# Group-norm statistics kept as per-channel columns instead of broadcast rows in a fused attention and covariance-gate kernel

**Profiler page.** One profiled execution on the slowest core, in us unless ns is written; L12 is line 12 of the kernel. 1 busy time (PEld: TensorE's weight loads), 2 busy tenths in 40 slices (PEclk: granted clock), 3 DMA queues, 4 the chain that ended last, 5 costly groups with the idle time before them and its releaser, 6 DMA issues.

```text
span 215.2 us, 3693 instructions; the slowest of 8 cores (211.7 to 215.2 us)
## 1 busy us (share of the span) xinstructions
PE 198.0 (92%) x1486; PEld 141.3 (66%) x1486; DVE 162.3 (75%) x278; ACT 94.4 (44%) x128; POOL 35.5 (16%) x44
## 2 busy tenths in 40 slices
PE   2599999899999859799999699999999999999994
PEld 2334434344445848454479588899988888888883
DVE  4469978999998984799984665486299999755553
ACT  2536736667732691398844767675440000000000
POOL 2000000000000101100001000000069999910000
PEclk9999999999999996999999999999999999999999
DMA  6999599999999994160987399899907899999955
GB/s 136 258 330 336 191 367 332 343 333 330 271 207 182 204 210 100 42 133 0 187 163 141 64 184 204 171 106 238 204 9 285 327 363 340 343 359 354 360 204 198
DMA packets 67505, 49.01 MB, mean 228 GB/s; under 512 B 60064, under 2 KB 60576, under 8 KB 65824
## 3 DMA queue, kind: packets, MB, share of 16 engines
q1 hardware_dynamic: 65472, 42.48, 77.4%
q10 hardware_dynamic: 2016, 6.29, 8.2%
HBM read 17.30 MB, written 16.78 MB: 158 GB/s over the span
## 4 chain that ended last, share of the span: by engine, by line
PE 54%; DVE 7%; ACT 3%; issue 1%; POOL 0%; DVEq 0%; ACTq 0%
PE TP L861 15%; PE G L861 9%; PE ROW L861 7%; PE X L861 4%; PE G L875 3%; PE MAT L861 2%; PE COL L883 2%; PE X L875 2%; PE G L990 2%; PE G L991 1%; PE ROW L889 1%; ACT parts L450 1%; PE X L981 1%; PE ROW L999 1%; DVE rest L698 1%
## 5 line engine op out<-in xcount | busy, mean ns | idle before, releaser
L936 PE MATMUL G<-parts 128*128 128x512 f16 x96 | 37.5, 391 | 3.1 <-DVE parts L578 3.0
L578 DVE TENSOR_TENSOR parts<-xs,parts 128x1024 f16<-128x1024 f32 x24 | 28.4, 1219 | 9.3 <-ACT parts L401 9.3
L401 ACT ACTIVATE parts<-xs 128x1024 f16<-128x1024 f32 x24 | 24.3, 1051 | 20.2 <-DMA xs<-in_x 20.2
L401 ACT ACTIVATE kept<-xs 128x1024 f16<-128x1024 f32 x28 | 28.8, 1050 | 7.8 <-DMA xs<-in_x 4.3
L937 PE MATMUL G<-parts 128*128 128x384 f16 x96 | 32.1, 334 | 0.0
L526 DVE TENSOR_TENSOR kept<-xs,kept 128x1024 f16<-128x1024 f32 x20 | 24.4, 1232 | 9.5 <-ACT kept L401 9.4
L936 PEld LDWEIGHTS G<-parts 128*128 128x128 f16 x96 | 9.5, 99 | 19.1 <-DVE parts L578 6.3
L861 PE MATMUL TP<-wsp,xs 128*128 128x256 f16 x168 | 20.3, 272 | 0.0
L395 POOL TENSOR_TENSOR xs<-xs,rest 128x512 f32<-128x512 f32 x12 | 15.6, 1303 | 27.6 <-DVE rest L804 27.6
L861 PE MATMUL G<-wf,xs 128*128 128x256 f16 x168 | 19.5, 273 | 0.0
L861 PEld LDWEIGHTS TP<-wsp,xs 128*128 128x128 f16 x168 | 16.4, 100 | 2.8 <-issue 0.4
(11 more groups left out here) (231 smaller groups left out, 325.6 us busy)
## 6 DMA issues: line engine op xcount, KB each, us to landing
xs<-in_x SPq DMA_DIRECT2D x13, 1024.0 KB, 21.0
out<-xs SPq DMA_DIRECT2D x19, 512.0 KB, 5.7
out<-xs ACTq DMA_DIRECT2D x10, 512.0 KB, 8.7
xs<-in_x SPq DMA_DIRECT2D x6, 512.0 KB, 9.1
out<-xs ACTq DMA_DIRECT2D x4, 256.0 KB, 2.4
out<-xs SPq DMA_DIRECT2D x2, 256.0 KB, 2.3
xs<-kept SPq DMA_TRANSPOSE x28, 4.9
kept<-in_L_conv_w SPq DMA_DIRECT2D x16, 16.0 KB, 1.7
```

Of the source, the lines that this page charges most:

```text
L401: copy = lambda o, i: nc.scalar.activation(o, i, ACT.Copy)
L578: tt(half_of(gr)[:, :, C:2 * C], x_g, half_of(gr)[:, :, 0:C], ALU.subtract).then_inc(l_done, 1)
L936: mm(G0[:, :], h[:, 0:P], h, **io)
```

**Old kernel.**

| | before |
|---|---|
| time, median of 3 runs | 218.63 us (218.07 to 220.27) |
| the profiled execution: its own time | 217.09 us |
| the profiled execution: span of its slowest core | 215.2 us |
| spans of the 8 cores | 212.7, 214.6, 211.7, 215.2, 212.6, 213.9, 212.7, 214.5 us |
| mean granted clock of the 8 cores | 1.000, 0.992, 1.000, 0.990, 1.000, 1.000, 1.000, 0.992 |
| busy on the slowest core | PE 198.0, DVE 162.3, ACT 94.4, POOL 35.5 us |

**Computes.**

```python
# layer 0: x = x + gamma * (q @ softmax(p p^T)) + q,  q = gn(x) as (positions, channels), p = q^T
s = einsum('bcn,bnd->bcd', p, q);  m = softmax(s, axis=-1)
out = gamma * (q @ m) + q
# layer 1: x = x + gate * gn(x)
cov = covariance of a 48 x 48 crop of gn(x)          # 256 x 256
y = mean over a row of sqrt(cov) by 5 Newton-Schulz steps
gate = sigmoid(conv(relu(conv(y, w1, b1)), w2, b2))  # on 1x1: only the centre taps count
gn(v) = (v - mean_group) / sqrt(var_group + 1e-5)
```

**Patch.** Both statistics are kept with one channel per partition. The channel sums come from products with a single column of ones; the diagonal of the Gram matrix is summed by the same operation that masks it; group means come from one product with a 128 x 128 matrix `gavg` that holds 1/(8*16384) inside each block of 8 channels. The two rows that centring needs are made on TensorE from `sbc` (the sums along the free axis) times identity and `gavg`; `dgr` is built on ScalarE. For the second statistic, four row products by `stat` and `onesf` become column products. `beta` is turned into a row by products as `alpha` is. Five of the eight R steps move behind the exponentials, and one S step from there to `w1`; the unused products (12 and 4) go.

```diff
-CHAIN = [("sums", "SS", GRAM_BANKS), ("asm", "RRRRRR", GRAM_BANKS), ("rank", "RRS", GRAM_BANKS),
+CHAIN = [("sums", "SS", GRAM_BANKS), ("asm", "RR", GRAM_BANKS), ("mid", "R", GRAM_BANKS),
+         ("rank", "RRRRR", GRAM_BANKS),
...
-CHAIN += [("w1", "EE", ROOT_BANKS), ("w2", "EE", ROOT_BANKS), ("gate", "EE", ROOT_BANKS), ("last", "E", ROOT_BANKS)]
+CHAIN += [("w1", "SEE", ROOT_BANKS), ("w2", "EE", ROOT_BANKS), ("gate", "EE", ROOT_BANKS), ("last", "E", ROOT_BANKS)]
...
+        ident_gavg, onesf = sb("ident_gavg", [P, 2 * P]), sb("onesf", [P, P])
+        ident, gavg = ident_gavg[:, 0:P], ident_gavg[:, P:2 * P]
...
+        sums_ps, mean_ps, sq_ps = (COL[:, C + KB * i:C + KB * (i + 1)] for i in (0, 2, 3))
+        mw_ysum_ps = COL[:, C + 4 * KB:C + 6 * KB].rearrange("p (k a) -> p k a", a=2)
+        q_ps, ymean_ps, ysq_ps = (ROW[:, 2 * KB + KB * i:3 * KB + KB * i] for i in (0, 2, 3))
...
+        def sum_and_mean_rows(a):
+
+            return ROW[:, :].rearrange("p (k a c) -> p a k c", k=KB, a=2)[:, a]
...
+            act.wait_ge(e["sums"], 1)
+            copy(mom[:, 0, :], sums_ps).then_inc(e["scol"], 1)
+            act.wait_ge(e["scol"], 1)
+            for k in range(KB):
+                last = nc.scalar.activation(sbc[:, k, :], onesf[:, :], ACT.Identity, scale=mom[:, 0, k:k + 1])
+            last.then_inc(e["sbc"], 1)
+
             act.wait_ge(l_done, GROUPS)
             act.wait_ge(e["fold_d"], 1)
             fill("asm")
+            act.wait_ge(e["r0"], 1)
+            for k in range(KB):
+                last = nc.scalar.activation(dgr[:, k, :], ident, ACT.Identity, scale=r0col[:, k:k + 1])
+            last.then_inc(e["dgr0"], 1)
+            fill("mid")
...
-            def column(dst, per_group):
-
-                pick = picks[:, turn[0]]
-                turn[0] = 1 - turn[0]
-                link(tt(pick, mask[:, :, :],
-                        per_group.rearrange("p (a g) -> p a g", a=1).broadcast_to([P, KB, NG]), ALU.mult))
-                return v.reduce_sum(dst, pick, AX.X)
...
-            for k in range(KB):
-                tt(dgm[:, k], diag_blocks(k), ident2[:, :, :], ALU.mult).then_inc(e["dgm"], 1)
+            for k in (1, 0):
+                v.tensor_tensor_reduce(out=dgm[:, k], in0=diag_blocks(k), in1=ident2[:, :, :], scale=1.0, scalar=0.0,
+                                       op0=ALU.mult, op1=ALU.add, accum_out=mom[:, 1, k:k + 1]).then_inc(e["dcol"], 1)
 
             dve.wait_ge(e["S"], 1)
             link(whole())
-            dve.wait_ge(e["sums"], 1)
-            v.reduce_sum(gst[:, 0, :], groups(ROW[:, 0:C]), AX.X)
-            for last in row_to_column(scol, ROW[:, 0:C]):
-                link(last)
-
-            dve.wait_ge(e["diag"], 1)
-            link(v.reduce_sum(gst[:, 1, :], groups(COL[:, C:2 * C]), AX.X))
-            link(ts(gst[:, :, :], gst[:, :, :], 1.0 / (GN * N), None, ALU.mult))
-            mean = gst[:, 0, :]
-            link(tt(sqm[:, :], mean, mean, ALU.mult))
-            link(stt(out=ve[:, :], in0=gst[:, 1, :], scalar=EPS, in1=sqm[:, :], op0=ALU.add, op1=ALU.subtract))
-            column(vecol[:, :], ve[:, :]).then_inc(e["ve"], 1)
-
-            ts(groups(nm_row[:, :]), spread(mean), -1.0, None, ALU.mult)
-            link(column(mcol[:, :], mean))
-            ts(nmcol[:, :], mcol[:, :], -1.0, None, ALU.mult)
-            link(stt(out=shcol[:, :], in0=mcol[:, :], scalar=-float(N), in1=scol[:, :], op0=ALU.mult, op1=ALU.add))
-
-            dve.wait_ge(e["r0"], 1)
-            for k in range(KB):
-                last = ts(dgr[:, k, :], ident[:, :], r0col[:, k:k + 1], None, ALU.mult)
-            last.then_inc(e["dgr0"], 1)
-            for k in range(KB):
-                last = stt(out=Sc[:, k, :], in0=nm_row[:, :], scalar=shcol[:, k:k + 1], in1=Sc[:, k, :], op0=ALU.mult, op1=ALU.add)
+            dve.wait_ge(e["mom"], 1)
+            link(cp(mcol, mean_ps))
+            link(tt(sqm[:, :], mcol, mcol, ALU.mult))
+            stt(out=vecol[:, :], in0=sq_ps, scalar=EPS, in1=sqm[:, :], op0=ALU.add, op1=ALU.subtract).then_inc(e["ve"], 1)
+            ts(nmcol[:, :], mcol, -1.0, None, ALU.mult)
+            link(stt(out=nshcol[:, :], in0=mcol, scalar=float(N), in1=mom[:, 0, :], op0=ALU.mult, op1=ALU.subtract))
+
+            dve.wait_ge(e["srows"], 1)
+            for k in range(KB):
+                last = stt(out=Sc[:, k, :].rearrange("p (k c) -> p k c", k=KB), in0=sum_and_mean_rows(1), scalar=nshcol[:, k:k + 1],
+                           in1=Sc[:, k, :].rearrange("p (k c) -> p k c", k=KB), op0=ALU.mult, op1=ALU.add)
             link(last)
             for k in range(KB):
-                last = stt(out=Sc[:, k, :], in0=ROW[:, 0:C], scalar=nmcol[:, k:k + 1], in1=Sc[:, k, :], op0=ALU.mult,
-                           op1=ALU.add)
+                last = stt(out=Sc[:, k, :].rearrange("p (k c) -> p k c", k=KB), in0=sum_and_mean_rows(0), scalar=nmcol[:, k:k + 1],
+                           in1=Sc[:, k, :].rearrange("p (k c) -> p k c", k=KB), op0=ALU.mult, op1=ALU.add)
             last.then_inc(e["Sc"], 1)
...
-            for a, col in enumerate((mcol, shcol)):
-                last = tt(stat[:, a], onesf[:, :].rearrange("p (a c) -> p a c", a=1).broadcast_to([P, KB, P]),
-                          col[:, :].rearrange("p (n a) -> p n a", a=1).broadcast_to([P, KB, P]), ALU.mult)
-            last.then_inc(e["stat"], 1)
+            ts(mstat[:, :, 1], nshcol[:, :], -1.0, None, ALU.mult).then_inc(e["mstat"], 1)
...
-            fill("rank")
...
-            dve.wait_ge(e["rows"], 1)
-            v.reduce_sum(gst1[:, 0, :], groups(ROW[:, C:2 * C]), AX.X)
-            for last in row_to_column(mwcol, ROW[:, 0:C]):
-                link(last)
-            dve.wait_ge(e["qrow"], 1)
-            link(v.reduce_sum(gst1[:, 1, :], groups(MAT[:, 0:C]), AX.X))
-            link(ts(gst1[:, :, :], gst1[:, :, :], 1.0 / (GN * N), None, ALU.mult))
-            ymean = gst1[:, 0, :]
-            link(tt(sqm[:, :], ymean, ymean, ALU.mult))
-            link(stt(out=ve[:, :], in0=gst1[:, 1, :], scalar=EPS, in1=sqm[:, :], op0=ALU.add, op1=ALU.subtract))
-            column(vecol[:, :], ve[:, :]).then_inc(e["ve1"], 1)
-            link(column(ycol[:, :], ymean))
-            link(stt(out=bzcol[:, :], in0=mwcol[:, :], scalar=-1.0, in1=ycol[:, :], op0=ALU.mult, op1=ALU.subtract))
+            dve.wait_ge(e["mw"], 1)
+            link(cp(mw_ysum[:, :, :], mw_ysum_ps))
+            cp(ymom[:, 0, :], mw_ysum[:, :, 1])
+            dve.wait_ge(e["q_done"], 1)
+            cp(ymom[:, 1, :], q_ps).then_inc(e["ymom"], 1)
+            dve.wait_ge(e["ymom_ps"], 1)
+            link(cp(ycol, ymean_ps))
+            link(tt(sqm[:, :], ycol, ycol, ALU.mult))
+            stt(out=vecol[:, :], in0=ysq_ps, scalar=EPS, in1=sqm[:, :], op0=ALU.add, op1=ALU.subtract).then_inc(e["ve1"], 1)
+            link(stt(out=bzcol[:, :], in0=mw_ysum[:, :, 0], scalar=-1.0, in1=ycol, op0=ALU.mult, op1=ALU.subtract))
+            tt(c0col[:, :], ycol, mcol, ALU.add)
             dve.wait_ge(e["r1"], 1)
             tt(nb1[:, :], r1col[:, :], bzcol[:, :], ALU.mult).then_inc(e["nb1"], 1)
-            stt(out=groups(bz_row[:, :]), in0=groups(ROW[:, 0:C]), scalar=-1.0, in1=spread(ymean), op0=ALU.mult, op1=ALU.subtract)
-            link(tt(c0[:, :], ymean, mean, ALU.add))
...
+            link(tt(betacol[:, :], alphacol[:, :], bzcol[:, :], ALU.mult))
+            link(tt(betacol[:, :], betacol[:, :], c0col[:, :], ALU.add))
+            for k in range(KB):
+                last = ts(sbc[:, k, :], ident, betacol[:, k:k + 1], None, ALU.mult)
+            last.then_inc(e["dgb"], 1)
             dve.wait_ge(e["alpha"], 1)
             link(cp(alpha[:, :], COL[:, C:2 * C]))
             tt(V[:, :, :], alpha[:, :].rearrange("p (a c) -> p a c", a=1).broadcast_to([P, KB, C]), Wm[:, :, :],
                ALU.mult).then_inc(e["wfh"], 1)
-            link(tt(beta[:, :], alpha[:, :], bz_row[:, :], ALU.mult))
-            tt(groups(beta[:, :]), groups(beta[:, :]), spread(c0[:, :]), ALU.add).then_inc(e["beta"], 1)
+            dve.wait_ge(e["beta_ps"], 1)
+            cp(beta[:, :], G0[:, 0:C]).then_inc(e["beta"], 1)
+            link(cp(COL[:, 0:C], G0[:, 0:C]))
             dve.wait_ge(e["wf"], 1)
             dve.wait_ge(e["wfh"], 1)
             tt(wf[:, :, 1, :], V[:, :, :], wf[:, :, 0, :], ALU.subtract).then_inc(e["q"], 1)
             dve.wait_ge(e["beta"], 1)
-            link(cp(COL[:, 0:C], beta[:, :]))
...
-            def row_of(ps, lhs, rhs):
-                for k in range(KB):
-                    last = mm(ps, lhs(k), rhs(k), start=(k == 0), stop=(k == KB - 1))
-                return last
...
-            mm(ROW[:, 0:C], onesf[:, :], accd[:, 0:C], start=True, stop=False)
-            mm(ROW[:, 0:C], onesf[:, :], accp[:, 0:C], start=False, stop=False)
-            mm(ROW[:, 0:C], onesf[:, :], accp[:, C:2 * C], start=False, stop=True).then_inc(e["sums"], 1)
+            for m in range(KB):
```

(127 more changed lines are left out.)

**Effect.** The kernel now needs 1.1% more time.

| | before | after |
|---|---|---|
| time, median | 218.64 us (218.07 to 220.27, 4 runs) | 221.05 us (219.63 to 222.48, 4 runs) |
| ratio, 95% interval | | 1.0114 (1.0069 to 1.0159) |
| the profiled execution: its own time | 217.09 us | 221.96 us |
| the profiled execution: span of its slowest core | 215.2 us | 220.0 us |

The account below looks back on a forecast made before the run. TensorE waiting on short dependent VectorE steps and fp32 row products, from exponentials to first crop eviction, was taken as the bound; 3.1 us gained less 0.5 given back makes 2.6, forecast 216.1 us, range 214.2 to 218.4.

Parts of the forecast that it names:

- The step that failed: Chain after the exponentials: W ready at 79.6 us, then S times W until 82.3 at the low clock.
- the late ring copies hold back S times W: Way to slower, with sparse column products leaving the clock low: together over 4 us, ending at 220.5 us; slower 0.11.
- The exponentials: First statistic, after centring: start at 76.8 us instead of 77.31, 0.5 us gained, not VectorE's 2.5.
- The first crop eviction: End of the second statistic's chain: eviction, before at 89.62 us, moves 3.1 us earlier, the exponentials' 0.5 included.
- The row products: Second statistic: row products take 3.09 us; the same eight fp32 passes with one column take 0.95.
- The beta products: Before the last stage, on a busy TensorE: beta's products add 0.4 to 0.6 us, given back.
- The sum: Whole kernel: 3.1 us gained at the eviction less 0.5 given back is 2.6 us.
- The unused products: Their removal risks a low clock into the crop units, each then costing up to 1.1 us more.

**Why the forecast of a gain was wrong.**

The forecast was 216.1 us (214.2 to 218.4) with faster as the likeliest outcome; measured were 221.05 us, a ratio to before of 1.0114 (1.0069 to 1.0159).

**The main cause.** Of the eight ring copies (ScalarE's copies of transposed parts out of PSUM), five instead of two stand behind the exponentials on ScalarE, and there a wait for DMA transposes stands in front of them. TensorE's eighth and last ring step now needs the bank that the first of these copies empties, and TensorE works in order, so the product of the centred Gram matrix with `Wm` (S times W) stands behind a DMA; with only two late copies no ring step waited for one. On the slowest core the copy waited 2.36 us for the transposes, TensorE stood empty for 3.88 us, the product began 2.8 us after its operand was ready, and from there TensorE ran at half clock for 13.7 us. With that one wait moved behind the copies, and nothing else, the kernel took 216.45 us, a ratio of 0.9915 (0.9873 to 0.9957): 2.0% (4.4 us) between two places of a wait that, where it stood, no longer protected anything.

**How the loss divides.** With the wait left in place and TensorE kept busy by 24 unused products during it, the ratio was 0.9972 (0.9943 to 1.0001). So about 1.4% (3 us) of the 2.0% was the lower clock that followed the empty stretch, and some 0.6% (1.3 us) the delay itself with the fillers' own cost. Each share is a difference of two ratios and uncertain by about 0.5%, so the first is clear of noise and the second barely. The row on which this rests is the granted clock, 0.50 to 0.59 over 15 us in the changed kernel and 1.00 on the core where the fillers closed the gap. By the Trainium skill, "TensorE: Matmul & The Clock Gate" (Part 1: The HAM clock gate), the array is clocked by how busy it has been recently and runs at 1.2 GHz instead of 2.4 when it has been idle. Behind the hold these runs agree, with fp32 passes of 256 columns at 0.43 us for two after the fillers and 0.85 us for two without them; the clock also fell where no long idle time stood before it, which is told below.

**The step that failed.** The forecast said that S times W would run "until 82.3", from `Wm` at 79.6. `Wm` came at 79.67 us on the slowest core, so what comes before it was sized well. The product then ran from 82.5 to 86.2. Its start had been taken from its operand alone: the sum had no term for the ring step that stands in front of it, and none for a lower clock behind the hold. The forecast had named "the late ring copies hold back S times W" as the way to slower, at 220.5 us, and gave slower a chance of 0.11. What it did not do was to follow that hold through ScalarE's program to the transposes. Core 3, the slowest before and the one that the forecast rests on, shows no such wait. Five other cores of the same execution do, for 0.4 to 1.3 us; there it was harmless, as the product was already free to start. The timeline of core 7 of the kernel before:

```profile
79.15 1.94 ACT L401 ACTIVATE xs<-G 128x1024 f16<-128x1024 f16 x2 [1.28 <-DMA xs<-kept]
79.36 1.22 PE L875 MATMUL MAT<-Wm,work 128*128 128x256 f32 x2 [2.64 <-DVE Wm L648]
```

In the changed kernel the transposes ended at 80.58 us on the core that came out slowest, 2.3 us behind the end of its exponentials, and the product had to wait for them.

**The gains that were forecast.** They were there:

- The exponentials: forecast 0.5 us earlier; on five of eight cores of the changed kernel they began 8.65 us after the Gram matrix instead of 9.4, so 0.75. On the other three, each with a low stretch that began between 74.0 and 77.1 us, they began 8.9 to 9.6 us after it.
- The first crop eviction (ScalarE's first copy of a crop product out of PSUM): forecast 3.1 us earlier, from 21.7 to 18.6 us behind the Gram matrix. With the wait moved the cores show 17.6 to 19.2; the mean over the eight cores fell from 20.7 to 18.2, by 2.6 us.
- The row products: priced at 3.09 us against 0.95 for columns, but the first figure is from a core at the lower clock for most of it and the second from full clock. Six cores of the kernel before did them in 1.89 us, as core 0 in its timeline, so at full clock the columns save 0.94 us and not 2.1:

```profile
80.65 1.89 PE L889 MATMUL ROW<-Wm,stat 128*128 128x256 f32 x8
```

- The beta products: forecast 0.4 to 0.6 us given back. From the first copy of the crop's high parts to the end of the span it took 118.8 us before and 119.2 to 119.3 after: 0.45 us. The two products on the slowest core stand one behind the other in its timeline:

```profile
159.44 0.61 PE L893 MATMUL COL<-dgr,onesf 128*128 128x128 f32 x4
...
159.89 0.61 PE L893 MATMUL G<-sbc,onesf 128*128 128x128 f32 x4
```

- The sum: forecast 2.6 us. With the wait moved the kernel gained 0.85% (0.4 to 1.3%), 1.9 us. A part of the eviction's gain goes again: each core has a stretch of 3.4 us or more at half clock, most of them over the first crop units (2.32 us instead of 1.26 for one). From the eviction to the end of the span the cores took 126.3 to 127.6 us, against 125.6 to 125.7 before.

**The unused products.** That they go was counted as a risk to the clock. They were no cause: put back into the changed kernel they gave 1.0111 (1.0071 to 1.0151), the same as without them, since they now ran behind the empty stretch. With the wait moved as well they gave 0.9909 (0.9872 to 0.9947), the same as the 0.9915 without: five of eight cores kept the full clock, and the product stood 1.29 us behind its operand on all eight.

**Late copies without columns.** In the kernel before, with its row statistics, the late copies alone gave 1.0080 (1.0042 to 1.0119), and 1.0040 (1.0016 to 1.0064) with the wait moved behind them. So the plan of the fill costs time without the columns, while the columns with that plan and the wait moved gain. The wait's own share is not shown in this pair, as the intervals overlap and only three of eight cores waited for the transposes, for up to 0.7 us. What the pair shows is that late copies cost something beside the wait. By the traces it is that the eighth ring step comes late and 12 unused products stand behind it, so the product ran 1.3 to 2.8 us behind its operand even with the wait moved. In the changed kernel with the wait moved, where these 12 are gone, it ran 0.1 us behind it on all eight cores. Late copies in the kernel before without the 12 products, and the columns with all ring steps early, were not tried.

**What to carry to other kernels.**

When filling work is moved past a wait, move or drop the wait with it: ask for each wait which instruction still needs it, and follow the moved work through the banks it frees to the engine that works in order behind it. Look for the wait on every core, not on the slowest alone; the core that loses by it may be another one. Where a wait emptied TensorE here, unused products helped in front of the instruction that waits (from 1.1% slower than the kernel before to level with it) and not behind it. A price read from a row is to be taken at the clock of that row.

**What the runs showed of the hardware.**

In the changed kernel an idle stretch of TensorE could cost more in clock than in time: 13.7 us at half clock on the core with 3.88 us of idle time, 10.2 us on the one with 2.09. It did not always: the core with 2.58 us had two separate stretches of 3.4 us, and the one with 1.90 us a single one. In the long stretch of the slowest core the fp32 column products, eight passes of one or two columns, took 1.71 and 1.85 us instead of 0.95 and 1.05.

The clock also fell with no long gap. With the wait moved, TensorE's longest idle times before the low stretch of core 5 were 2.24 and 1.40 us; the column products then ran almost without a pause from 81.2 us, and still the clock went down behind them, to a mean of 0.87 from 80 to 85 us and 0.78 from 85 to 90. With 12 unused products of 256 columns in front of S times W and 4 between the column products, no core of eight had a low stretch there.

Another low stretch, beginning between 73 and 78 us and 3.4 us long on all cores but one, goes with the late ring copies. No core had one in the kernel before. With the late copies it was there on some cores of every execution traced: four of eight in the changed kernel, two with the wait moved, and two in the kernel before with late copies alone, where the statistics are still rows. In all of these TensorE stands empty for 2.1 to 2.2 us shortly before, in the place of ring steps that now run later. That this gap is the cause is not shown.

The Gram matrix ended between 66.1 and 68.2 us on the cores of the profiled execution before and between 66.6 and 69.9 us after, with the same loads. This is why cores are compared here from its end.
